# Cross attention: both layer normalisations of a step applied by Pool, with mean and root as operands per row

### What does this kernel compute?

```
def _layernorm(x, axis=-1, eps=1e-05):
    m = jnp.mean(x, axis=axis, keepdims=True)
    v = jnp.var(x, axis=axis, keepdims=True)
    return (x - m) / jnp.sqrt(v + eps)

x = _layernorm(x + _L0_attn_ref(x, L0_attn_Wqkv, L0_attn_Wout), axis=-1)
x = _layernorm(x + _L0_xattn_ref(x, ctx_1024, ctx_1024, ...), axis=-1)
x = _layernorm(x + _L0_ffn_ref(x, L0_ffn_Wg, L0_ffn_Ws1, ...), axis=-1)
```

### Which lines change?

The two functions leave DVE's program and stand in Pool's. On DVE the root was the second tensor operand, broadcast along the row; on Pool both mean and root are scalar operands per row. The first `normalise(0)`, inside the self attention, stays on DVE. In Pool's step they stand behind the root of step i-2 and ahead of the weight cut, the sends and the product of the softmax of step i.

```diff
-            def x2(i):
-                dve.wait_ge(s["rstd"], i + 1)
-                for t in range(2 * i, 2 * i + 2):
-                    nc.vector.scalar_tensor_tensor(out=act[:, t, :], in0=act[:, t, :], scalar=moments[:, t, 0:1],
-                                                   in1=y_rstd[:, t:t + 1].broadcast_to((P, D)), op0=ALU.subtract,
-                                                   op1=ALU.mult).then_inc(s["x2"], 1)
...
             def body(i):
                 if i:
                     keys(i, 0)
-                if i + 1 < STEPS:
-                    normalise(i + 1)
                 if i >= 1:
                     softmax_sum(i - 1, 1)
...
                 keys(i, 3)
-                if i >= 2:
-                    x2(i - 2)
                 if i == FIRST_SORT:
...
                 if n == 2:
-                    x2(14)
                     values_low(last, 2, late_bank)
...
-                if n == 7:
-                    x2(15)
...
+            def x2(i):
+                pool.wait_ge(s["rstd"], i + 1)
+                for t in range(2 * i, 2 * i + 2):
+                    nc.gpsimd.tensor_scalar(act[:, t, :], act[:, t, :], moments[:, t, 0:1], y_rstd[:, t:t + 1], ALU.subtract,
+                                            ALU.mult).then_inc(s["x2"], 1)
+
+            def normalise(i):
+                pool.wait_ge(pr["s"]["rstd"], 1 if 2 * i + 2 <= FIRST_PAIRS else 2)
+                for t in range(2 * i, 2 * i + 2):
+                    nc.gpsimd.tensor_scalar(act[:, t, :], act[:, t, :], mean[:, t:t + 1], rstd[:, t:t + 1], ALU.subtract,
+                                            ALU.mult).then_inc(s["xn"], 1)
...
                 if i >= 2:
                     y_scale(i - 2)
+                    x2(i - 2)
+                if i + 1 < STEPS:
+                    normalise(i + 1)
                 if i < E:
                     cut(i + 1, i)
...
             norm(STEPS - 1, 1)
-            y_scale(14)
-            y_scale(15)
+            for i in (14, 15):
+                y_scale(i)
+                x2(i)
```

### Where does the old version spend its time?

The page is one execution under the profiler, slowest core; times in us unless marked ns, Lnnn a source line. Parts: engine busy times, 40 slices in busy tenths (PEclk is TensorE's granted clock), DMA queues, the critical chain, the costliest instruction groups (busy, mean ns, idle before and its releaser), DMA issues.

```text
span 731.8 us, 25720 instructions
## 1 busy us (share of the span) xinstructions
PE 664.4 (91%) x10344; PEld 565.7 (77%) x10344; DVE 540.2 (74%) x1398; ACT 413.1 (56%) x974; POOL 322.0 (44%) x330
## 2 busy tenths in 40 slices
PE   6999899989899999999999896885989999999992
PEld 3777777768699899999999795785767777778772
DVE  6898989953788788888888888465476444587895
ACT  3676666652566566666666554452554555556651
POOL 4457556523433233332222226665105725752881
PEclk9999999986999999999999989898999999999997
DMA  8221121000400000000000001004202272321222
GB/s 266 83 68 39 36 60 51 3 2 3 124 10 23 24 25 25 24 9 10 10 10 10 2 9 41 27 30 120 73 26 63 80 200 58 105 74 56 62 69 72
DMA packets 52162, 38.10 MB, mean 52 GB/s; under 512 B 4048, under 2 KB 48592, under 8 KB 52048
## 3 DMA queue, kind: packets, MB, share of 16 engines
q1 hardware_dynamic: 47952, 28.07, 13.3%
q0 software_dynamic: 4096, 8.40, 3.8%
HBM read 19.94 MB, written 16.52 MB: 50 GB/s over the span
## 4 chain that ended last, share of the span: by engine, by line
PE 61%; DVE 16%; POOL 10%; issue 9%; ACT 2%; DMA 1%; POOLq 0%; DVEq 0%; ACTq 0%
PE banks L1096 5%; POOL x_sorted L535 5%; PE banks L939 4%; PE banks L966 4%; PE banks L940 4%; PE banks L941 4%; PE banks L976 3%; POOL sa_prob L320 3%; PE banks L1098 3%; PE banks L1097 3%; PE banks L987 3%; PE banks L170 2%; DVE ff_hidden L1320 2%; PE banks L226 2%; PE banks L1117 2%
## 5 line engine op out<-in xcount | busy, mean ns | idle before, releaser
L1586 POOL TENSOR_TENSOR ca_prob<-ca_prob,ca_rsum 128x1024 f32<-128x1024 f32 x32 | 60.9, 1906 | 170.4 <-DVE ca_rsum L1222 170.2
L320 POOL TENSOR_TENSOR sa_prob<-sa_logit,sa_top 128x512 f32<-128x512 f32 x64 | 65.4, 1043 | 66.5 <-DVE sa_top L268 63.5
L1320 DVE TENSOR_TENSOR ff_hidden<-ff_gated,banks 128x256 f32<-128x256 f32 x110 | 46.1, 419 | 60.5 <-ACT ff_gated L1524 59.9
L1610 POOL DMA_INDIRECT ff_back<-y_sorted,rt_pos x64 | 61.8, 966 | 53.5 <-DMA y_sorted<-ff_rows 35.0
L939 PE MATMUL banks<-ca_t_hi,ca_wqk 128*128 128x256 f32 x256 | 79.1, 309 | 5.1 <-DVE ca_t_lo L1197 2.1
L535 POOL DMA_INDIRECT x_sorted<-act,rt_pos x64 | 61.9, 967 | 45.8 <-DVE rt_pos L519 27.1
L940 PE MATMUL banks<-ca_t_hi,ca_wqk 128*128 128x256 f32 x256 | 74.6, 291 | 0.0
L941 PE MATMUL banks<-ca_t_lo,ca_wqk 128*128 128x256 f32 x256 | 74.5, 291 | 0.0
L1524 ACT ACTIVATE ff_gated<-banks 128x256 f32<-128x256 f32 x110 | 42.3, 384 | 54.4 <-PE banks L1098 54.3
L1461 ACT ACTIVATE ca_o<-banks 128x512 fp32r<-128x512 f32 x64 | 34.8, 596 | 52.4 <-PE banks L987 52.4
L369 ACT ACTIVATE sa_pt<-banks 128x512 f32<-128x512 f32 x64 | 35.1, 595 | 47.7 <-PE banks L226 47.7
(11 more groups left out here) (202 smaller groups left out, 1994.9 us busy)
## 6 DMA issues: line engine op xcount, KB each, us to landing
x_sorted<-zeros SPq DMA_DIRECT2D x9, 512.0 KB, 3.4
ff_rows<-x_sorted SPq DMA_DIRECT2D x8, 512.0 KB, 6.6
y_sorted<-ff_rows SPq DMA_DIRECT2D x8, 512.0 KB
ca_cn<-in_ctx SPq DMA_DIRECT2D x16, 128.0 KB, 2.1
ca_w_raw<-in_L_ffn_We SPq DMA_DIRECT2D x16, 128.0 KB, 2.2
out<-ff_total SPq DMA_DIRECT2D x7, 256.0 KB
w<-in_L_ffn_We SPq DMA_DIRECT2D x2, 512.0 KB, 5.3
x_sorted<-act,rt_pos POOLq DMA_INDIRECT x64, 2.2
```

The source lines that it names most:

```text
L320: nc.gpsimd.tensor_tensor(heads(prob[:, i % 2, part]), heads(logit[:, i % 2, part]), over_keys(top[:, i % 2, hs]), ALU.subtract).then_inc( ...
L1320: nc.vector.tensor_tensor(hidden[:, n % 2, :], gated[:, n % 2, :], ps_u[n % 2][:, FF:2 * FF], ALU.mult).then_inc(f["mul"], 1)
L1586: nc.gpsimd.tensor_tensor(heads(prob[:, p, :]), heads(prob[:, p, :]), over_keys(rsum[:, p, :]), ALU.mult).then_inc(s["norm"], 1)
L1610: nc.gpsimd.indirect_dma_start(back[half][:, kth, t, :], None, h["y"], bass.IndirectOffsetOnAxis(h["pos"][:, kth, t:t + 1], 0)).then_inc(h ...
```

### How long did it take before?

| | before |
|---|---|
| median of 3 timed runs | 731.2 us (730.55 to 731.3) |
| profiled execution | 733.57 us |
| its span on the core | 731.8 us |
| PE busy | 664.4 us (91%) |
| DVE busy | 540.2 us (74%) |
| ACT busy | 413.1 us (56%) |
| POOL busy | 322.0 us (44%) |
| chain that ended last | PE 61%, DVE 16%, POOL 10%, issue 9% |
| indirect send of rows, L535 | 64 times, mean 967 ns |

### Did it help?

The kernel now needs 0.55% more time.

| | median, us | ratio to before, 95% interval |
|---|---|---|
| before | 731.2 (728.69 to 731.31, 5 runs) | 1 |
| changed | 734.62 (733.14 to 736.61, 5 runs) | 1.0055 (1.0035 to 1.0075) |

The change makes the kernel slower: by 3.4 us between the medians, by 0.35% to 0.75% (2.6 to 5.5 us) by the interval. The profiled executions don't show this in their ends: before's took 733.57 us (span 731.8 us), which is slower than all five timed runs of it, and the changed kernel's took 733.14 us (span 731.4 us), its fastest. So the two traces are compared by stretches, not by their spans.

What follows compares the result with a forecast made beforehand. TensorE was taken to bound the cross attention, with Pool's sends on the path from step 13. Terms +2.0 - 1.3 = +0.7 us, less a few tenths of softmax waits, gave +0.2 us: 731.4 us, range 729.3 to 733.6.

Steps and rivals of the forecast that it cites:

- The ordinary steps: Cross attention steps without sends: TensorE nearly always busy, DVE has slack, so moving about 1.2 us of DVE work gains nothing.
- The sends of the sorted rows: From step 13 Pool issues twelve indirect transfers a step; TensorE waits 9.2 and 7.8 us, so they are on the path.
- closed loop: Last send steps: loop product, TensorE, DVE variance, root, sends, product; nothing of Pool's new work is hidden there.
- Six instructions of 0.3 to 0.4 us: Pool ahead of its sends, four new instructions in step 14 and two in step 15: about 2.0 us later.
- strongest way to the other side: Pool instructions with per-row operands take 0.7 us each; six cost 4.2 us, and the time is 733.9 us.
- The first send leaves 1.3 us earlier: DVE's run of work before the positions loses two x2 and one normalise, about 0.5 us each; 1.3 of 1.5 us taken.
- TensorE's waits for DVE's softmax: TensorE's 4.4 us of waits for the DVE softmax end sooner with a lighter DVE, by a few tenths of a us.
- The sum: Whole kernel: +2.0 - 1.3 = +0.7 us, less a few tenths for softmax waits, +0.2 us: no change that can be told.

### Why was the prediction wrong?

The forecast was no change that can be told, 731.4 us with a range to 733.6 us; the time was 734.62 us, outside it. The main cause: in steps 14 and 15 of the cross attention three pairs of normalisations stand on Pool directly ahead of its sends, where Pool is the path. One instruction took 798 ns there, and the stretch from the first send to Pool's first softmax product behind the last one grew by 5.2 us, from 62.13 to 67.36 us. Point by point:

- **The ordinary steps gain nothing, since TensorE bounds them.** Right but for a small gain. A step took 19.34 us before and 19.28 us after, at full clock in both; seven of them gained 0.43 us.
- **The sends of the sorted rows are on the path, as a closed loop of Pool, TensorE and DVE.** Right, and this is where the loss lies. With the three pairs of steps 14 and 15 alone put back on DVE the ratio to before went from 1.0055 to 0.9989, and the stretch of sends from 67.36 to 61.82 us (before: 62.13 us). With only these three pairs and the last two behind the loop on Pool the ratio was 1.0111 and the stretch 67.04 us.
- **Six instructions of 0.3 to 0.4 us cost about 2.0 us.** This is the step that failed. One takes 798 ns, so six take 4.8 us, and the stretch grew by 5.2 us. The estimate took one select of the same size (292 ns; another select of that size took 398 ns) and a `tensor_tensor` of four times the width (1043 ns), and no row had the form with two operations and two per-row operands. Each of these rows is of a single operation. An estimate on a straight line through the 1043 ns at 512 columns and the 1906 ns of the softmax product at 1024, both of the kernel before, is 0.40 us for one operation at 128 columns and 0.79 us for two, which is what the instruction with two operations took. That the price follows the number of operations, and not the kind of the operands, isn't shown: the form with two broadcast instructions of 128x256, 613 ns each, changed both at once. The prediction's strongest way to the other side had named the dearer price, 0.7 us an instruction and 733.9 us, and that is nearly what came; the range ended below it, at 733.6 us, and it should have carried more of the weight. The Trainium skill, "GPSIMD Engine Reference", section "Engine selection", puts elementwise work with two inputs on GpSimd at about half of VectorE's speed and calls one-input work roughly line-rate. This case does not agree with the second: the instruction has one tensor input and took 798 ns, against 346 ns for the same work on VectorE, a factor of 2.3. The first is not tested by this pair, whose forms differ.
- **The first send leaves 1.3 us earlier, since DVE's run of sorting is relieved.** Right in kind. From DVE's variance in step 12 to the first send the gain was 2.8 us in the two traces, and 1.7 us as the mean of three kernels with DVE relieved in steps 12 and 13 against three without. Pool's new work in step 13 was hidden in its wait for the positions, as forecast (6.21 us before, 2.50 us after).
- **TensorE's waits for DVE's softmax shrink by a few tenths.** They shrank by 1.1 us from 400 to 530 us (4.4 to 3.3). How much of that reached the end isn't shown, as it lies inside the stretches already counted.
- **The sum.** +5.2 (sends) - 1.7 (up to the first send, where DVE sorts) - 0.4 (seven ordinary steps) = +3.1 us, and the medians differ by 3.4 us; the stretches before and behind these spread too much to be counted. The prediction's own sum took 0.5 us off for the softmax waits (+0.7 became +0.2). With the 798 ns in place of the estimate it would have been 4.8 - 1.3 - 0.5 = +3.0 us, or 734.2 us.

### What carries over to other kernels?

An engine that is idle half the time can still be the path for three steps: before work is moved to it, find the stretch in which it is serial (here twelve indirect transfers of 0.96 + 0.30 us each) and place the work outside, per step if need be. A moved instruction is priced by a row of the same operation, operand kinds and width on the new engine; without such a row, two rows of other operations are no bracket, and the range must hold the dear case that the prediction itself names. When two profiled executions end alike though their timed medians differ, cut both traces at the same events, since noise of an early stage can hide the difference.

### What did the runs show of the hardware?

- On Pool `tensor_scalar` with two operations and two per-row operands took 798 ns for 128x128 of f32 (786 to 817 ns in 62 instances). A `tensor_tensor` with one side broadcast took 613 ns for 128x256, 1045 ns for 128x512 and 1907 ns for 128x1024, so between the last two sizes 1.68 ns a column. For a pair of tiles two instructions of one operation over 256 columns took 1,226 ns, two instructions of two operations over 128 columns 1,596 ns.
- TensorE's clock makes a stall dearer than its length. In the changed kernel TensorE stood still for 7.2 us, waiting for Pool; the eight transposes behind the wait took 1.97 us, against 1.04 us with no stall ahead of them, and the projections followed at 0.21 us apiece before they came to 0.12 us. The granted clock was 1.00 from 445 to 450 us, at the level of 2.4 GHz, and 0.52 from 450 to 455 us, nearly all at the level of 1.2 GHz. Behind the second wait it differed: in the three kernels with DVE's normalisations in these steps it was 2.1 us, and the transposes took 1.09, 1.59 and 1.81 us; in the three with Pool's it was 5.0 to 5.7 us, and they took 1.97 us each time. The mean granted clock of the three steps of sends is 0.92 before and 0.88 after. The Trainium skill, "TensorE: Matmul & The Clock Gate", section "HAM oscillation — how this bites in real kernels", describes this, a wait inside a loop after which every round starts cold, that is at the lower clock. The trace agrees: behind the two waits of the changed kernel, 7.2 and 5.6 us, the granted clock was 0.52 and 0.56 (450 to 455 and 480 to 485 us).
